# Opening in column halves, W_V and W_O loaded and rounded later, in a float32 graph-attention kernel

**Trace summary.** The page is one execution under the profiler, slowest core; times in us unless marked ns, Lnnn a source line. Parts: engine busy times, 40 slices in busy tenths (PEclk is TensorE's granted clock), DMA queues, the critical chain, the costliest instruction groups (busy, mean ns, idle before and its releaser), DMA issues.

```text
span 109.7 us, 1710 instructions; the slowest of 8 cores (106.1 to 109.7 us)
## 1 busy us (share of the span) xinstructions
PE 100.8 (92%) x483; PEld 85.0 (78%) x483; DVE 69.3 (63%) x150; ACT 45.1 (41%) x87; POOL 17.4 (16%) x55
## 2 busy tenths in 40 slices
PE   4948999999999999999999999999999999999910
PEld 4816788889888888889888898888888888888900
DVE  0019994497497643897627933594736888576870
ACT  2223281668766532222272322722226034529660
POOL 6000020000020000028000000009000004337550
PEclk9999999999999999999999999999999999999995
DMA  0899999997470000000000000000000000021655
GB/s 11 151 313 314 239 314 276 334 352 244 143 274 25 0 0 0 6 0 0 0 0 0 0 0 0 6 0 3 0 0 0 0 0 0 6 99 56 231 191 191
DMA packets 6280, 10.36 MB, mean 94 GB/s; under 512 B 1024, under 2 KB 1536, under 8 KB 6272
## 3 DMA queue, kind: packets, MB, share of 16 engines
q1 hardware_dynamic: 5840, 9.87, 29.5%
q10 hardware_dynamic: 432, 0.39, 1.2%
HBM read 8.16 MB, written 2.10 MB: 94 GB/s over the span
## 4 chain that ended last, share of the span: by engine, by line
PE 86%; DMA 6%; DVE 2%; issue 1%; POOLq 1%; ACTq 0%; ACT 0%; DVEq 0%
PE ring L335 35%; PE ring L400 20%; PE ring L358 10%; PE gram L443 7%; DMA stage<-wT_lang 6%; PE ring L431 4%; PE cross_T L335 3%; PE aux L335 2%; PE ring L365 2%; PE aux L464 1%; PE aux L473 1%; PE cross_T L454 1%; POOLq L43 1%; DVE stage L845 0%; DVE stats L806 0%
## 5 line engine op out<-in xcount | busy, mean ns | idle before, releaser
L335 PE MATMUL ring<-hT_hi,w_hi 128*128 128x512 f32 x40 | 15.6, 391 | 0.0
L335 PE MATMUL ring<-hT_lo,w_hi 128*128 128x512 f32 x40 | 15.6, 389 | 0.0
L335 PE MATMUL ring<-hT_hi,w_lo 128*128 128x512 f32 x40 | 15.6, 389 | 0.0
L540 ACT ACTIVATE zT<-ring 128x512 fp32r<-128x512 f32 x14 | 8.4, 598 | 16.8 <-PE ring L335 13.3
L540 ACT ACTIVATE w_hi<-ring 128x512 fp32r<-128x512 f32 (+1 forms) x13 | 7.3, 564 | 19.1 <-PE ring L400 11.9
L683 DVE TENSOR_TENSOR w_lo<-ring,w_hi 128x512 fp32r<-128x512 f32 (+1 forms) x13 | 8.4, 650 | 10.5 <-ACT w_hi L540 10.4
L683 DVE TENSOR_TENSOR zT<-ring,zT 128x512 fp32r<-128x512 f32 x14 | 9.5, 689 | 8.3 <-ACT zT L540 8.2
L400 PE MATMUL ring<-w_hi,hT_hi 128*128 128x512 f32 (+1 forms) x36 | 13.2, 368 | 0.0
L400 PE MATMUL ring<-w_hi,hT_lo 128*128 128x512 f32 (+1 forms) x36 | 13.2, 367 | 0.0
L400 PE MATMUL ring<-w_lo,hT_hi 128*128 128x512 f32 (+1 forms) x36 | 13.2, 365 | 0.0
L687 DVE TENSOR_TENSOR w_lo<-stage,w_hi 128x512 fp32r<-128x512 f32 x16 | 10.5, 694 | 0.9 <-ACT w_hi L532 0.9
(11 more groups left out here) (129 smaller groups left out, 180.2 us busy)
## 6 DMA issues: line engine op xcount, KB each, us to landing
stage<-xT SPq DMA_DIRECT2D x8, 256.0 KB, 8.9
out<-stage SPq DMA_DIRECT2D x7, 256.0 KB, 2.1
stage<-wT_grav SPq DMA_DIRECT2D x4, 256.0 KB, 8.8
stage<-w_v SPq DMA_DIRECT2D x4, 256.0 KB, 6.8
stage<-wT_o SPq DMA_DIRECT2D x4, 256.0 KB, 7.2
stage<-x SPq DMA_DIRECT2D x1, 1024.0 KB, 10.5
stage<-wT_lang SPq DMA_DIRECT2D x3, 256.0 KB, 7.3
stage<-x SPq DMA_DIRECT2D x1, 768.0 KB, 6.7
```

What stands on the lines that cost most here:

```text
L335: last = pe.matmul(psum, a, b, start=(n == 1), stop=(n == 3 * len(pairs)))
L540: act.activation(dst, bank(name), ACT.Copy).then_inc(hi_written, 1)
```

**Old kernel.**

| | before |
|---|---|
| median of 3 runs | 110.89 us |
| the profiled execution: its time / span of its slowest core (core 7) | 111.19 us / 109.7 us |
| spans of the 8 cores | 106.1 to 109.7 us |
| PE, DVE, ACT, POOL busy (core 7) | 92%, 63%, 41%, 16% |
| chain that ended last | PE 86%, DMA 6%, DVE 2%, issue 1% |
| HBM read, written | 8.16 MB, 2.10 MB |
| `stage<-xT` x8, 256 KB each, issue to landing | 8.9 us |
| `stage<-wT_o` x4, 256 KB each, issue to landing | 7.2 us |
| `stage<-x` x1, 1024 KB, issue to landing | 10.5 us |

**Reference program.**

```python
z_l = h @ W_lang.T;  z_g = h @ W_grav.T;  v = h @ W_V.T
zn  = z_l / max(norm(z_l), 1e-8)
A_l = relu(zn @ zn.T) * not_eye
d2  = max(sq + sq.T - 2 * z_g @ z_g.T, 0)          # sq = sum(z_g * z_g)
A_g = exp(-d2 / (2 * sigma**2)) * not_eye
K   = gate * row_stochastic(A_l * adj) + (1 - gate) * row_stochastic(A_g * adj)
out = layernorm(x + (K @ v) @ W_O.T)
```

**Modification.** The first chunk of xT, too, is loaded and rounded in two halves of its columns, by a transfer and a ScalarE rounding for each half, and the first products go over column halves: the left half for j = 0 and 1, then the right half, then j = 2 and 3 whole. Later projection jobs wait for their weights chunk by chunk instead of for all four. The loads of W_V are issued only after job ("z", 0, GRAV, 0) is done, those of W_O after job ("z", 0, GRAV, 3). The roundings of W_V stand one or two z parts later on ScalarE and VectorE; those of W_O stand between the z parts of ("z", 1, LANG, 1) to ("z", 1, LANG, 3), ahead of `columns(0)`. The transfers that come after W_O in SyncE's order (rows of x, adjacency, gate and sigma) move with it.

```diff
@@ -121,8 +121,10 @@
         shift = sb("shift", [P, GROUPS * TILES])
 
         stage_loaded = [[sem(f"stage_loaded{i}_{c}") for c in range(DC)] for i in range(4)]
-        first_loaded = [sem(f"first_loaded{h}") for h in range(2)]
-        first_hi_ready = sem("first_hi_ready")
+        first_w_loaded = [sem(f"first_w_loaded{h}") for h in range(2)]
+        first_h_loaded = [sem(f"first_h_loaded{h}") for h in range(2)]
+        first_w_hi_ready = sem("first_w_hi_ready")
+        first_h_hi_ready = sem("first_h_hi_ready")
         rows_loaded = [sem(f"rows_loaded{g}") for g in range(GROUPS)]
         small_loaded = sem("small_loaded")
         out_stored = sem("out_stored")
@@ -217,18 +219,21 @@
             def load(slot, c, src):
                 sp.dma_start(stage[slot][:, c, :], src).then_inc(stage_loaded[slot][c], 16)
 
-            for c in range(DC):
+            for half, cols_ in enumerate(HALVES):
+                sp.dma_start(stage[XT_SLOT[0]][:, 0, cols_], xT[0, 0][:, cols_]).then_inc(first_h_loaded[half], 16)
+            for c in range(1, DC):
                 load(XT_SLOT[0], c, xT[0, c])
-                if c > 0:
-                    load(W_SLOT[LANG], c, wT_lang[c])
+                load(W_SLOT[LANG], c, wT_lang[c])
             for c in range(DC):
                 load(W_SLOT[GRAV], c, wT_grav[c])
             for c in range(DC):
                 load(XT_SLOT[1], c, xT[1, c])
             sp.wait_ge(w_lo_ready[LANG], DC)
+            sp.wait_ge(ring_filled, JOB["z", 0, GRAV, 0] + 1)
             for c in range(DC):
                 load(W_SLOT[VAL], c, w_v[c])
             sp.wait_ge(h_lo_ready[0], DC)
+            sp.wait_ge(ring_filled, JOB["z", 0, GRAV, 3] + 1)
             for c in range(DC):
                 load(W_SLOT[OUT], c, wT_o[c])
             sp.wait_ge(w_lo_ready[GRAV], DC)
@@ -344,38 +349,53 @@
 
                 w, g = LANG, 0
                 operands = ((w_hi, hT_hi), (w_hi, hT_lo), (w_lo, hT_hi))
+
+                def product(c, n, j, cols_=slice(0, D), start=False):
+                    a, b = operands[n]
+                    pe.matmul(bank(("z", g, w, j))[:, cols_], a[w][:, c, j * P:(j + 1) * P], b[g][:, c, cols_],
+                              start=start, stop=False, skip_group_check=j < DC // 2)
+
+                pe.wait_ge(first_w_hi_ready, 1)
+                pe.wait_ge(first_h_hi_ready, 1)
+                for j in range(DC // 2):
+                    product(0, 0, j, HALVES[0], start=True)
+                pe.wait_ge(h_hi_ready[g], 1)
+                for j in range(DC // 2):
+                    product(0, 0, j, HALVES[1])
+                pe.wait_ge(w_hi_ready[w], 1)
+                for j in range(DC // 2, DC):
+                    product(0, 0, j, start=True)
                 for c in range(DC - 1):
-                    for n, (a, b) in enumerate(operands):
+                    for n in range(len(operands)):
                         if (c, n) == (0, 0):
-                            pe.wait_ge(first_hi_ready, 1)
-                        else:
-                            pe.wait_ge((w_hi_ready[w], h_lo_ready[g], w_lo_ready[w])[n], c + 1)
+                            continue
+                        pe.wait_ge((w_hi_ready[w], h_lo_ready[g], w_lo_ready[w])[n], c + 1)
                         if n == 0:
                             pe.wait_ge(h_hi_ready[g], c + 1)
                         for j in range(DC):
-                            if (c, n, j) == (0, 0, DC // 2):
-                                pe.wait_ge(w_hi_ready[w], 1)
-                            pe.matmul(bank(("z", g, w, j)), a[w][:, c, j * P:(j + 1) * P], b[g][:, c, :],
-                                      start=(c == 0 and n == 0), stop=False)
+                            product(c, n, j)
                 c = DC - 1
                 pe.wait_ge(w_lo_ready[w], DC)
                 pe.wait_ge(h_lo_ready[g], DC)
                 for j in range(DC):
                     for n, (a, b) in enumerate(operands):
                         last = pe.matmul(bank(("z", g, w, j)), a[w][:, c, j * P:(j + 1) * P], b[g][:, c, :],
-                                         start=False, stop=(n == 2))
+                                         start=False, stop=(n == 2), skip_group_check=j < DC // 2)
                     last.then_inc(ring_filled, 1)
 
             def z_job(g, w, j):
 
-                if j == 0:
-                    pe.wait_ge(w_lo_ready[w], DC)
-                    pe.wait_ge(h_lo_ready[g], DC)
                 name = ("z", g, w, j)
                 take(name)
                 part = slice(j * P, (j + 1) * P)
-                split3(bank(name), [(w_hi[w][:, c, part], w_lo[w][:, c, part], hT_hi[g][:, c, :], hT_lo[g][:, c, :])
-                                    for c in range(DC)]).then_inc(ring_filled, 1)
+                for c in range(DC):
+                    if j == 0:
+                        pe.wait_ge(w_lo_ready[w], c + 1)
+                        pe.wait_ge(h_lo_ready[g], c + 1)
+                    for n, (a, b) in enumerate(((w_hi, hT_hi), (w_hi, hT_lo), (w_lo, hT_hi))):
+                        last = pe.matmul(bank(name), a[w][:, c, part], b[g][:, c, :], start=(c == 0 and n == 0),
+                                         stop=(c == DC - 1 and n == 2))
+                last.then_inc(ring_filled, 1)
 
             def c_job(i):
 
@@ -527,7 +547,7 @@
         def _(act):
             def w_part(w, c):
 
-                again = w != GRAV and not (w == VAL and c == 0)
+                again = w != GRAV and c > 0
                 act.wait_ge(stage_loaded[W_SLOT[w]][c], 32 if again else 16)
                 act.activation(w_hi[w][:, c, :], stage[W_SLOT[w]][:, c, :], ACT.Copy).then_inc(w_hi_ready[w], 1)
 
@@ -591,10 +611,14 @@
                                scale=rstd[:, i:i + 1]).then_inc(out_ready[g], 1)
 
             for half, cols_ in enumerate(HALVES):
-                act.dma_start(stage[W_SLOT[LANG]][:, 0, cols_], wT_lang[0][:, cols_]).then_inc(first_loaded[half], 16)
+                act.dma_start(stage[W_SLOT[LANG]][:, 0, cols_], wT_lang[0][:, cols_]).then_inc(first_w_loaded[half], 16)
             act.wait_ge(zeros_ready, 1)
             act.activation(table_probe[:, :], zeros[:, 0:1].bitcast(F32), ACT.Copy).then_inc(table_ready, 1)
-            for c in range(DC):
+            for half, ready in enumerate((first_h_hi_ready, h_hi_ready[0])):
+                act.wait_ge(first_h_loaded[half], 16)
+                act.activation(hT_hi[0][:, 0, HALVES[half]], stage[XT_SLOT[0]][:, 0, HALVES[half]],
+                               ACT.Copy).then_inc(ready, 1)
+            for c in range(1, DC):
                 h_part(0, c)
             for c in range(DC):
                 w_part(GRAV, c)
@@ -606,25 +630,25 @@
             h_part(1, 2)
             h_part(1, 3)
             cross_copies(0, LANG)
+            z_part(0, GRAV, 1)
+            z_part(0, GRAV, 2)
             w_part(VAL, 0)
             w_part(VAL, 1)
-            z_part(0, GRAV, 1)
+            z_part(0, GRAV, 3)
             w_part(VAL, 2)
             w_part(VAL, 3)
-            z_part(0, GRAV, 2)
-            w_part(OUT, 0)
-            w_part(OUT, 1)
-            z_part(0, GRAV, 3)
-            w_part(OUT, 2)
-            w_part(OUT, 3)
             z_part(1, LANG, 0)
             cross_copies(0, GRAV)
             act.wait_ge(small_loaded, 64)
             act.activation(scal[:, 2:3], scal[:, 0:1], ACT.Exp, scale=-1.0).then_inc(sigma_exp, 1)
             act.activation(scal[:, 3:4], scal[:, 1:2], ACT.Exp).then_inc(sigma_exp, 1)
             z_part(1, LANG, 1)
+            w_part(OUT, 0)
             z_part(1, LANG, 2)
+            w_part(OUT, 1)
             z_part(1, LANG, 3)
+            w_part(OUT, 2)
+            w_part(OUT, 3)
             z_part(1, GRAV, 0)
             cross_copies(1, LANG)
             exps(0)
@@ -688,6 +712,8 @@
                                   ALU.subtract).then_inc(w_lo_ready[w], 1)
 
             def h_part(g, c):
+                if (g, c) == (0, 0):
+                    dve.wait_ge(first_h_hi_ready, 1)
                 dve.wait_ge(h_hi_ready[g], c + 1)
                 dve.tensor_tensor(hT_lo[g][:, c, :], stage[XT_SLOT[g]][:, c, :], hT_hi[g][:, c, :].bitcast(F32),
                                   ALU.subtract).then_inc(h_lo_ready[g], 1)
@@ -848,8 +874,8 @@
             dve.memset(zeros[:, :].bitcast(F32), 0.0).then_inc(zeros_ready, 1)
             for c in range(DC):
                 if c == 0:
-                    for half, ready in enumerate((first_hi_ready, w_hi_ready[LANG])):
-                        dve.wait_ge(first_loaded[half], 16)
+                    for half, ready in enumerate((first_w_hi_ready, w_hi_ready[LANG])):
+                        dve.wait_ge(first_w_loaded[half], 16)
                         dve.tensor_copy(w_hi[LANG][:, 0, HALVES[half]],
                                         stage[W_SLOT[LANG]][:, 0, HALVES[half]]).then_inc(ready, 1)
                 else:
```

(16 more changed lines are left out.)

**Outcome.** The kernel now needs 5.1% more time.

The changed kernel is slower: 116.88 us (median of 4 runs) against 110.75 us for the kernel before in the same comparison, a ratio of 1.051 with a 95% interval of 1.044 to 1.059. An execution in which some cores are granted a TensorE clock of 0.82 to 0.83 takes longer (125.45 us, one of the four here), so times are compared only between executions, or between single cores, that are near full clock.

The account below looks back on a forecast made before the run. The prediction took TensorE to bound the kernel and summed 110.9 - 1.0 (opening) + 1.9 (W_O roundings) + 0.7 (late gate and sigma) = 112.5 us, range 110.4 to 113.8.

Parts of the forecast that it names:

- TensorE bounds the kernel: TensorE's chain is unbroken from 8.75 us into the last stage, so only an earlier start or new stall moves the end.
- The opening gives about 1.0 us: First xT chunk loaded in halves: dense work starts 1 to 1.5 us earlier, about 1.0 us surviving the cold first matmuls.
- the way to the other side: Clock rises earlier on slowest cores, opening gives 2.5 us, VectorE recovers most delay: about 109.8 us; no separate chance given.
- The W_O roundings stall the Gram matrix: On VectorE, two roundings ahead of the z part stall the Gram matrix 0.6 us; four ahead of cols_d, 1.9 in all.
- Gate and sigma arrive at 43 to 44 us: Queued behind 2 MB, instead of there at 32.02 us, they hold ScalarE and VectorE another 0.5 to 1 us.

**Why the prediction was right in direction and wrong in size.**

The forecast was 112.5 us (110.4 to 113.8), slower; measured were 116.88 us. The main cause of the slowdown is the transfer of gate and sigma, half a kilobyte each, which now stand in the queue behind W_O and a megabyte of x. They landed at 43.2 to 44.1 us. ScalarE waited 6.2 to 7.7 us for them in front of a z part that TensorE's next Gram matrix needs, VectorE had no slack behind it, and TensorE stood still for 5.3 to 6.8 us. With only gate, sigma and the adjacency issued ahead of W_O's wait the kernel took 109.74 us, 7.1 less.

- "TensorE bounds the kernel, only an earlier start or a new stall moves the end." Right for the start and the stall, but a third thing moved the end, the half-pace stretch behind the stall. On core 4 its gain, its stall and its slower stretch add up to the 6.1 us by which the span grew. TensorE's chain before was unbroken on every core but core 5; there, on a core just as slow as core 7, job ("z", 0, GRAV, 0) waited 2.33 us for weights.
- "The opening gives about 1.0 us: dense work starts 1 to 1.5 us earlier, and the cold pace of the first matmuls takes some of it back." Right in kind, mis-sized: with the opening alone, nothing deferred, the kernel took 107.72 us against 110.87, so it gave 3.15. Dense work began 2.7 us earlier on core 7 (6.08 instead of 8.75), and the job ("z", 0, GRAV, 0) 2.9 us earlier. The cold pace took nothing back, for it ended earlier as well: four matmuls take 1.09 us from 14.59 us on before, and 1.08 from 10.81 with the opening alone. That is what the prediction named as the way to the other side (the clock rises earlier on the slowest cores, the opening gives 2.5 us), and this part of it came true; the other part, that VectorE recovers most of its delay, did not. The eight cores had begun that job at 18.5 to 22.0 us and now do at 17.4 to 19.1: the gain is on the late cores, and the slowest core sets the time. How much of it belongs to the halves and how much to the weights that are now waited for chunk by chunk was not tried; on core 5 the wait of 2.33 us for those weights is gone.
- "The W_O roundings stall the Gram matrix by 0.6 us and the spread, 1.9 us in all." Right. With the small transfers early TensorE idled 0.7 us before the Gram matrix and 0.7 before the spread, and the kernel took 2.0 us more than with the opening alone (109.74 and 107.72). With the roundings moved behind `columns` as well, 108.71: they then held up the next Gram matrix, by 0.9 us.
- "Gate and sigma arrive at 43 to 44 us and cost 0.5 to 1 us (0.7 in the sum)." This step failed: the term was 7.1 us. The arrival was right, 43.96 us on core 4, but by luck. W_O was issued at 30.8 us instead of the expected 35, and from there the last small transfer took 13 us instead of the expected 8 to 9; 1 MB of W_O and 1 MB of x stood in front of it and 768 KB more right behind (issued at 35.80). The cost was wrong because the arrival was set beside the z part's old date, 42.33 us on core 7. But the opening had moved TensorE forward: with the small transfers early that z part starts at 38.38 us on core 4, with them late at 44.28. VectorE, full from there to the Gram matrix, passed these 5.9 us on: the Gram matrix starts at 53.51 us instead of 47.62.
- The clock was no term of the sum. It fell to half in the stall, 1.2 GHz instead of 2.4, and the 16 matmuls of the Gram matrix took 3.75 us instead of 1.91. With the stall filled with matmuls of zeros the kernel took 114.80 us, 2.1 less. About 1.6 us of that is the clock: from the start of the Gram matrix to the end the cores took 59.9 to 60.1 us instead of 60.8 to 62.0. The rest is a Gram matrix that started earlier in that run.

The runs make a ladder: before 110.87 us, the opening alone 107.72 (-3.15), with the deferral but gate and sigma early 109.74 (+2.0, the roundings), the whole change 116.88 (+7.1, gate and sigma late, of which about 1.6 is the clock). With the small transfers left late and only the roundings moved away it took 115.24: the cause is the transfer, not the roundings.

The Trainium skill bears on two of these points. "DMA: Bandwidth & Descriptors", in "Queues, rings and completion order", says that SyncE's transfers share one ring on each of the DMA engines, whose descriptors are consumed in ring order; by that rule a small transfer waits for what was queued ahead of it. The trace agrees: 8.9 us for log_sigma issued behind 2 MB, 4.1 us issued ahead of them, behind W_V (both on core 4). The Trainium skill's page "TensorE: Matmul & The Clock Gate", Part 1, says that the idle state of TensorE's clock is 1.2 GHz and activity raises it to 2.4; the trace agrees, with a granted clock of 0.50 on core 4 from 49 to 59 us, across and behind the stall, and 1.00 after that.

**What to carry to other kernels.**

When a wait is put into the queue of a DMA issuer, look at everything that stands behind it in that queue, not only at the transfers it is meant for; give what is small and needed early its place ahead of the wait. When one part of a change moves the bottleneck engine forward, every deadline moves with it: compare arrivals with the new dates, not with those of the old trace. And a stall of some microseconds on TensorE is charged twice, once as the wait and once as the half-speed stretch behind it (here about 1.6 us behind a stall of 5.3 to 6.8).

**What the runs showed of the hardware.**

- The clock fell at different times on different cores in the same stall. Core 4 did its last matmul before it at 46.7 us, and the stretch 48 to 49 us already shows 0.88; on core 7, idle from 46.9 us, the granted clock was still 1.00 in the stretch 51 to 52 us and 0.52 in the next. Core 4 was back at 1.00 from 59 us, 5.5 us after it had resumed.
- How long a wait lowers the clock differs in these traces. A wait of 2.33 us on core 5 of the kernel before was followed by a granted clock of 0.71 in the stretch 20 to 21 us and 0.50 in the next two, though work had resumed at 19.83. With the small transfers early, the waits of 0.7 us before the Gram matrix and the spread left it at 1.00 on every core.
- The stretches of the kernel before show a granted clock of 1.00 on core 7 from the start, while four matmuls took 1.91 us at 11.45 us and 1.07 from 16.43 us. The trace holds no record of that core's clock before 14.2 us, where the pace changes. Before the first record the pace of the rows has to be read, not the column.
- A granted clock of 0.82 to 0.83 comes and goes for the same kernel. In one session the kernel before took 121.84 to 123.28 us in six of seven executions, with two to four cores at that clock, and 111.17 in the seventh, with none. In a session 13 minutes later, with the same chip number on record, it took 109.98 to 111.85 us in all 13. So nothing here shows that it belongs to a chip or to a kernel.
- On cores at 0.83 the kernel with the small transfers early took 99.9 to 100.2 us from the start of job ("z", 0, GRAV, 0) to the end, and that with the opening alone 99.5 to 99.8, where at full clock 2.0 us of whole time lay between them. The trace shows no wait before the Gram matrix or the spread on these cores: a slower TensorE hides the stalls that VectorE causes.
